# Residuals of a graph network added by accumulating DMAs, and lone groups shared out anew over the layers

## The diff under test

- Residuals: the loads into `res` and `iso_r` and VectorE's adds go. After VectorE's sum of a unit (`value`, two steps behind the load) GpSimd issues a DMA that reads the residual and adds it to the unit's buffer in place (`add_residual`); VectorE takes the statistics one step later in `spread`. The batch norm's constant is added on VectorE. There are 118 such DMAs of 1 MB: 23 connected units in each of layers 0, 2, 3 and 4, and 26 lone units in layer 0.
- Buffers: lone groups' two buffers change places from one group to the next (`value_of`, `kept_of`); `OWN` goes from 5 to 6, `GOT` from 6 to 7, `res` and `ED` go. Destination scores ride in the stored rows (264 columns for 260) and are no longer copied to `ED`.
- Steps: `load_steps` works out at which step SyncE loads a unit, and `gather_steps` does not place a gather before its buffer is free. The scatter and the norm come a step later.
- The share of lone units between connected ones is 0.75 times as large in layers 0 to 3 and twice as large in layer 4; a lone group's successor follows `LAG` steps behind it, not `LAG + 3`.

```diff
@@ schedule
-        turn[b] = (t + 1, g, n + LAG) if t < 4 else (0, g + FLY, n + LAG + 3)
+        turn[b] = (t + 1, g, n + LAG) if t < 4 else (0, g + FLY, n + LAG)
...
-            due += share + (n_levels[g] - 1 if t else 0)
+            due += (2 if t == 4 else 0.75) * share + (n_levels[g] - 1 if t else 0)
...
+        if v.t == 0 or (v.con and v.t > 1):
+            v.added = added
+            added += 1
+        chain = (v.con, v.b if v.con else v.g % FLY)
+        moved[chain] = moved.get(chain, 0) + (16 if v.t == 0 or (v.con and v.t > 1) else 0) + (128 if v.t == 4 else 0)
+        v.moved = moved[chain]
...
+def load_steps(units, lead, to_free, to_rows):
+    at, last = {}, {0: -lead}
+    for v in units:
+        if v and v.con:
+            last[v.t + 1] = v.s + to_rows
+    taken = {(v.t, v.g): v.s for v in units if v and not v.con}
+    for v in units:
+        if v and (v.con or v.t == 0):
+            step = v.s - lead
+            if v.con:
+                step = max(step, last[v.t])
+                if v.before:
+                    step = max(step, v.before.s + to_free)
+            elif v.g >= 3:
+                step = max(step, taken[2, v.g - 3] + to_free)
+            assert step <= v.s
+            at.setdefault(step, []).append(v)
+    return at
+
+def gather_steps(units, lead, GOT, to_sum):
+    jobs = [(v, k) for v in units if v and v.con and v.t for k in range(v.levels)]
+    steps, free = [], None
+    for v, k in reversed(jobs):
+        free = v.s - lead if free is None else min(v.s - lead, free - 1)
+        steps.insert(0, free)
+    at = {}
+    for n, (v, k) in enumerate(jobs):
+        if n >= GOT:
+            steps[n] = max(steps[n], jobs[n - GOT][0].s + to_sum)
+        if n:
+            steps[n] = max(steps[n], steps[n - 1])
+        at.setdefault(steps[n], []).append((v, k))
+    return at
...
-    RW = C + 4
-    MW = C + 8
+    RW = C + 8
...
-        OWN, GOT, RES, FLY, NORMS = 5, 6, 2, 3, 4
+        OWN, GOT, FLY, NORMS = 6, 7, 3, 4
-        TO_VALUE, TO_SCALE, TO_NORM, TO_PRODUCT, TO_TAKE = 2, 3, 4, 5, 6
-        LAG = TO_TAKE - TO_VALUE
+        TO_SUM, TO_SPREAD, TO_SCALE, TO_NORM, TO_PRODUCT, TO_TAKE = 2, 3, 4, 5, 6, 7
+        LAG = TO_TAKE - TO_SPREAD
-        gather_at = gather_steps(units, 3)
+        gather_at = gather_steps(units, 3, GOT, TO_SUM)
+        load_at = load_steps(units, 3, TO_PRODUCT, TO_PRODUCT)
...
-                            if v.t in WITH_RES:
-                                at_least(e, "res_used", v.r - RES + 1)
...
-                                landed(e.dma_start(res[v.r % RES][:], source), f"res_in{v.r % RES}")
...
-                            landed(e.dma_start(iso_r[b][:], xs_dram[:, v.g * NB:(v.g + 1) * NB, :]), f"iso_in{b}")
...
-                    def add_to_residual(v):
...
-                            done(tt(r[:], r[:], repeated(bn_add[:], NB), ALU.add), "res_more")
...
+                    def add_residual(v):
+                        if v is None or not (v.t == 0 or (v.con and v.t > 1)):
+                            return
+                        at_least(e, "summed", v.added + 1)
+                        if v.con:
+                            if v.t == 0:
+                                x = xs_dram[:, R0 + v.g * NB:R0 + (v.g + 1) * NB, :]
+                            else:
+                                kept_landed(e, con[KEPT[v.t - 2], v.g])
+                                x = x_dram[v.t - 1][:, v.g * NB:(v.g + 1) * NB, :]
+                            landed(e.dma_start(own[v.b][:, :, 0:C], x, accum_op=ALU.add), f"con_moved{v.b}")
+                        else:
+                            landed(e.dma_start(value_of(v)[:], xs_dram[:, v.g * NB:(v.g + 1) * NB, :], accum_op=ALU.add),
+                                   f"iso_moved{v.g % FLY}")
...
-                        add_to_residual(unit(s))
                         for v, k in gather_at.get(s, []):
                             gather(v, k)
+                        add_residual(unit(s - TO_SUM))
                         scatter(unit(s - TO_PRODUCT))
...
+                        if v.t == 0:
+                            if v.i < 2:
+                                at_least(e, "bn", 1)
+                            link(tt(o, o, repeated(bn_mul[:], NB), ALU.mult))
+                            done(tt(o, o, repeated(bn_add[:], NB), ALU.add), "summed")
+                        else:
+                            gathered(v)
+                            if v.t == 3:
+                                done(ts(o, o, 0.0, None, ALU.max), "summed")
+                            elif v.t > 1:
+                                e.sem_inc(sem("summed"), 1)
+
+                    def spread(v):
+                        if v is None:
+                            return
+                        if v.t == 0 or (v.con and v.t > 1):
+                            moved_here = v.moved - (128 if v.t == 4 else 0)
+                            at_least(e, f"con_moved{v.b}" if v.con else f"iso_moved{v.g % FLY}", moved_here)
...
                         take(unit(s - TO_TAKE))
-                        value(unit(s - TO_VALUE))
+                        value(unit(s - TO_SUM))
                         weigh(unit(s))
+                        spread(unit(s - TO_SPREAD))
                         shift(unit(s - TO_SCALE))
...
-                        e.activation(rows[v.k % 2][:, 2 * j:2 * j + 2, :], p[:, :, 0:RW], ACT.Copy)
-                        r = v.g * NB + 2 * j
-                        done(e.activation(ED[:, r:r + 2, :], p[:, :, RW:RW + 4], ACT.Copy), "rows")
+                        done(e.activation(rows[v.k % 2][:, 2 * j:2 * j + 2, :], p[:, :, 0:RW], ACT.Copy), "rows")
```

More of the change, by code:

```diff
@@ L32 @@
     g: int
+    s: int = 0
     i: int = 0
@@ L38 @@
     kept: int = 0
-    outs: int = 0
-    r: int = 0
+    moved: int = 0
+    added: int = 0
     w: int = 0
@@ L90, in schedule @@
         spaced.append(v)
-    i = k = r = w = job = pair = slot = row_pair = 0
+    i = k = added = w = job = pair = slot = row_pair = 0
     iso_slots = {True: 0, False: 0}
     holds = [None] * OWN
-    loads, kept, outs = [0] * OWN, [0] * OWN, [0] * OWN
-    for v in spaced:
+    loads, kept, moved = [0] * OWN, [0] * OWN, {}
+    for s, v in enumerate(spaced):
         if v is None:
             continue
-        v.i, v.pair, v.slot = i, pair, slot
+        v.s, v.i, v.pair, v.slot = s, i, pair, slot
         i += 1
@@ L130, in schedule @@
     return spaced
[L133 to L140, removed]
+def load_steps(units, lead, to_free, to_rows):
[28 more added lines that the diff above has]
+            steps[n] = max(steps[n], steps[n - 1])
+        assert steps[n] <= v.s
+        at.setdefault(steps[n], []).append((v, k))
     return at
@@ L235, in fast_path @@
         mult = sb("mult", [P, R])
-        WG = {t: sb(f"WG{t}", [P, KC, MW]) for t in range(1, 5)}
+        WG = {t: sb(f"WG{t}", [P, KC, RW]) for t in range(1, 5)}
         W4I = sb("W4I", [P, KC, C])
@@ L475, in _ @@
                     for t in range(1, 5):
-                        go(e.memset(WG[t][:, :, C:MW], 0.0))
+                        go(e.memset(WG[t][:, :, C:RW], 0.0))
                     at_least(e, "win_in", 16 * WIN_ROWS)
@@ L827, in _ @@
                             out_mm(n - 2)
-        OWN, GOT, RES, FLY, NORMS = 5, 6, 2, 3, 4
-        WITH_RES = (0, 2, 3, 4)
+        OWN, GOT, FLY, NORMS = 6, 7, 3, 4
         KEPT = (0, 2, 3)
-        TO_VALUE, TO_SCALE, TO_NORM, TO_PRODUCT, TO_TAKE = 2, 3, 4, 5, 6
-        LAG = TO_TAKE - TO_VALUE
+        TO_SUM, TO_SPREAD, TO_SCALE, TO_NORM, TO_PRODUCT, TO_TAKE = 2, 3, 4, 5, 6, 7
+        LAG = TO_TAKE - TO_SPREAD
         units = schedule(CON, ISO, n_levels, FLY, LAG, OWN)
         steps = len(units)
-        gather_at = gather_steps(units, 3)
+        gather_at = gather_steps(units, 3, GOT, TO_SUM)
+        load_at = load_steps(units, 3, TO_PRODUCT, TO_PRODUCT)
         con = {(v.t, v.g): v for v in units if v and v.con}
         iso = {(v.t, v.g): v for v in units if v and not v.con}
-        last_of = [max(v.i for v in units if v and v.con and v.t == t) for t in range(5)]
-        end_of = [next(v for v in units if v and v.i == last_of[t]) for t in range(5)]
         for b in range(XB):
@@ L848, in fast_path @@
         goes_on["got_in5"] = "mine_in", 16 * R
-        goes_on["out_con0"] = "theirs_in", 16 * len(fetches)
-        goes_on["out_con1"] = "win_in", 16 * WIN_ROWS
+        goes_on["con_moved0"] = "theirs_in", 16 * len(fetches)
+        goes_on["con_moved1"] = "win_in", 16 * WIN_ROWS
         second = ExitStack()
@@ L858, in fast_path @@
             got = [nb(f"got{i}", [P, NB, RW]) for i in range(GOT)]
-            res = [nb(f"res{i}", [P, NB, C]) for i in range(RES)]
             rows = [row0, nb("row1", [P, NB, RW])]
-            iso_v = [nb(f"iso_v{i}", [P, NB, C]) for i in range(FLY)]
-            iso_r = [nb(f"iso_r{i}", [P, NB, C]) for i in range(FLY)]
```

(75 more changed lines are left out.)

16 lines of the change are left out of this document (removed).

## The computation

```python
edge_index = jnp.stack([src, dst])
x = _layernorm(x + _L0_gnn_ref(x, src, dst, ...))          # segment sum, two matmuls, batch norm
x = _layernorm(x + _L1_gnn_ref(x, edge_index, ...))        # GAT of 4 heads, layer norm, relu, GAT of 1 head
x = _layernorm(x + _L2_gnn_ref(x, edge_index, ...))        # GAT of 4 heads, relu
x = _layernorm(x + _L3_gnn_ref(x, edge_index, ...))        # GAT of 4 heads
# GAT: h = x @ W; e = leaky_relu(es[src] + ed[dst]); softmax of e over the edges of a node; sum of h[src] * weight; + b
```

## The kernel as it stood

| | before |
|---|---|
| time, median of 3 runs | 5676.63 us (5673.0 to 5676.65) |
| the profiled execution, its time | 5674.67 us |
| its span in the trace | 5672.9 us |
| TensorE busy | 3644.7 us (64%) |
| VectorE busy | 3201.5 us (56%) |
| ScalarE busy | 2433.0 us (43%) |
| GpSimd busy | 3350.1 us (59%) |
| chain that ended last | POOL 19%, PE 16%, DVE 14%, issue 8%, ACT 4%, DMA 3% |

### One profiled run, no edit

One profiled execution on the slowest core, in us unless ns is written; L12 is line 12 of the kernel. 1 busy time (PEld: TensorE's weight loads), 2 busy tenths in 40 slices (PEclk: granted clock), 3 DMA queues, 4 the chain that ended last, 5 costly groups with the idle time before them and its releaser, 6 DMA issues.

```text
span 5672.9 us, 54526 instructions
## 1 busy us (share of the span) xinstructions
PE 3644.7 (64%) x18054; PEld 3012.4 (53%) x18054; DVE 3201.5 (56%) x5921; ACT 2433.0 (43%) x5395; POOL 3350.1 (59%) x2715
## 2 busy tenths in 40 slices
PE   5589968998856239967836858457587377314140
PEld 4477857887745137756625647345465256213130
DVE  4766412332212058857657577668586685665574
ACT  1133322332212017766736757445565366333242
POOL 3122576777777733338387176582583861786887
PEclk9799988999978669988968979778798688657565
DMA  3122224533344437756454378375685564544453
GB/s 120 52 89 89 92 65 111 128 123 114 110 109 103 76 126 268 275 145 204 111 162 131 124 239 249 105 226 180 186 290 134 192 216 133 193 160 106 160 153 111
DMA packets 293646, 845.64 MB, mean 149 GB/s; under 512 B 61444, under 2 KB 171150, under 8 KB 238830
## 3 DMA queue, kind: packets, MB, share of 16 engines
q1 hardware_dynamic: 158222, 547.93, 26.0%
q0 software_dynamic: 129088, 290.07, 22.9%
q10 hardware_dynamic: 6048, 4.07, 0.3%
HBM read 516.28 MB, written 325.58 MB: 148 GB/s over the span
## 4 chain that ended last, share of the span: by engine, by line
POOL 19%; PE 16%; DVE 14%; issue 8%; ACT 4%; DMA 3%; POOLq 0%; ACTq 0%; SPq 0%; DVEq 0%
POOL f_got L1005 12%; PE f_psum L1332 6%; PE f_psum L1344 6%; POOL out L1016 4%; DVE f_got L1130 3%; POOL out L1020 3%; DVE f_stats L1175 3%; DVE f_own L1133 2%; DVE f_own L1127 2%; PE f_psum L1321 2%; POOL f_iso_r L994 1%; DMA f_got<-fast_rows,f_pos 1%; ACT f_row L1275 1%; ACT f_xTs L1267 1%; DVE f_own L1156 1%
## 5 line engine op out<-in xcount | busy, mean ns | idle before, releaser
L1005 POOL DMA_INDIRECT f_got<-fast_rows,f_pos x1120 | 1450.4, 1295 | 1043.4 <-issue 599.2
L1332 PE MATMUL f_psum<-f_WG,f_xTs 128*128 128x264 f32 x2944 | 814.4, 410 | 200.9 <-ACT f_xTs L1267 146.9
L1344 PE MATMUL f_psum<-f_WG,f_xTs 128*128 128x256 f32 x2496 | 679.4, 405 | 229.3 <-ACT f_xTs L1267 147.7
L817 PE MATMUL f_psum<-f_W,f_hid 128*128 128x256 f32 x3136 | 732.4, 388 | 92.5 <-DVE f_z L654 92.5
L807 PE MATMUL f_psum<-f_xT,f_W 128*128 128x256 f32 x3136 | 751.5, 395 | 1.3 <-ACT f_xT L749 1.3
L1332 PEld LDWEIGHTS f_psum<-f_WG,f_xTs 128*128 128x128 f32 x2944 | 532.5, 202 | 341.6 <-ACT f_xTs L1267 163.8
L817 PEld LDWEIGHTS f_psum<-f_W,f_hid 128*128 128x128 f32 x3136 | 611.3, 195 | 183.4 <-issue 96.2
L386 POOL DMA_INDIRECT f_xg<-x,f_perm x392 | 387.6, 989 | 522.8 <-DVE f_perm L519 375.5
L807 PEld LDWEIGHTS f_psum<-f_xT,f_W 128*128 128x128 f32 x3136 | 612.9, 201 | 84.7 <-ACT f_xT L749 1.7
L1344 PEld LDWEIGHTS f_psum<-f_WG,f_xTs 128*128 128x128 f32 x2496 | 455.9, 204 | 340.3 <-ACT f_xTs L1267 162.1
L654 DVE COPY f_z<-f_psum 128x512 f32<-128x512 f32 x196 | 132.6, 688 | 890.4 <-PE f_psum L817 889.8
(11 more groups left out here) (234 smaller groups left out, 6145.0 us busy)
## 6 DMA issues: line engine op xcount, KB each, us to landing
fast_rows<-f_row SPq DMA_DIRECT2D x92, 1040.0 KB, 6.0
f_own<-fast_rows SPq DMA_DIRECT2D x92, 1040.0 KB, 8.6
f_res<-fast_x SPq DMA_DIRECT2D x92, 1024.0 KB, 8.0
fast_x<-f_own SPq DMA_DIRECT2D x69, 1024.0 KB, 5.8
fast_x<-f_xg SPq DMA_DIRECT2D x49, 1024.0 KB, 6.0
fast_h<-f_z SPq DMA_DIRECT2D x49, 1024.0 KB, 4.3
f_iso_v<-fast_h SPq DMA_DIRECT2D x26, 1024.0 KB, 4.7
f_iso_r<-fast_x SPq DMA_DIRECT2D x26, 1024.0 KB, 7.9
```

The costliest lines, as they stand in the source:

```text
L817: ins = e.matmul(psum[:, at:at + C], hid[n % 2][:, f, j * P:(j + 1) * P], W2[:, f, :], start=(f == 0), stop=(f == FC - 1))
L1005: landed(e.indirect_dma_start(got[n % GOT][:, j, :], None, rows_dram[v.t], by_index(pos[k][:, col:col + 1])), f"got_in{n % GOT}")
L1332: e.matmul(p[:, i * 512:i * 512 + MW], xT[n % 3][:, k, i * P:(i + 1) * P], WG[v.t + 1][:, k, :], start=(k == 0), stop=False)
L1344: e.matmul(p[:, at:at + C], xT[n % 3][:, k, i * P:(i + 1) * P], w, start=(k == 0), stop=False)
```

## Measured

The kernel needs nearly the same time, 0.45% more.

| | before | after |
|---|---|---|
| time, median of 5 runs | 5674.87 us (5670.53 to 5676.65) | 5699.69 us (5695.55 to 5705.11) |
| ratio, 95% interval | | 1.0045 (1.003 to 1.0059) |
| span of the profiled execution | 5672.9 us | 5693.8 us |

What follows compares the result with a forecast made beforehand. TensorE was taken to lead while layers multiply, GpSimd in the last layer. Shares -80, VectorE's adds -60, ScalarE -20, GpSimd +20 and the round trip +25 sum to -115 us: 5560 us, range 5400 to 5710.

Steps and rivals of the forecast that it cites:

- Moving ten lone units into the last layer: Layers 0 to 3 lose about 110 us where TensorE leads; the last layer gains 30 for scatters; net -80 us.
- VectorE's adds: Layers 2 and 4: VectorE loses 46 adds, 122 us; it leads nowhere for long, so half counts: -60 us.
- ScalarE's copies: ScalarE's copies to `ED` go, counted together with the shorter lone cycle: -20 us.
- GpSimd's adds against its issues: GpSimd loses adds of about 240 us and gains 118 issues of 180 to 350 us: +20 us.
- GpSimd's issue of an accumulating DMA: On GpSimd, each issue takes 1.5 to 3 us, judged from an accumulating gather of 128 rows at 1.54 us.
- The strongest way to the other side: An issue costs GpSimd 12 us, some 1,200 us net, a quarter on the path: 5,860 us; chance of slower 0.25.
- 33 units have little room: +25: Layer 0, 11 us a step: the new round trip of sum, issue, transfer and statistics adds 25 us.

## Looking back

### Why the prediction was wrong

The forecast was 5560 us, 115 us faster; measured was 5699.69, 25 us slower than before, inside the stated 5400 to 5710 but on the other side of the time before. One term of the sum was mis-sized, and it was the one that decides: the wait for the residual's round trip was priced at 25 us, in layer 0 alone, and cost 144 us, nearly all of it in the later layers.

The main cause: each residual is added by a DMA that GpSimd issues only after VectorE's sum, and VectorE needs the result one step later. Both engines work in order, so they wait for each other in turn, VectorE 622 us for the connected groups' landings and 193 us for the lone groups', GpSimd 683 us for the connected groups' sums. With the same 92 DMAs of the connected groups issued two steps earlier, off this round trip (the residual is then weighed with the rows, so this shows the cost and is no mend), VectorE's wait for them fell to 96 us and the kernel took 5556.04 us: where the DMAs stand costs 144 us (what the same DMAs cost by themselves is part of the -35 below).

The medians of the runs add up along one way (by differences; what the shares are worth depends on the rest, -85 in the kernel before and -60 in the changed one): before 5676; with the new shares alone 5591 (-85); with all the rest of the change too, but the residuals off the round trip, 5556 (-35); with them on it, as the change has it, 5700 (+144).

- Moving ten lone units into the last layer was forecast at -80 us. Measured alone in the kernel before: -85. That it came out right in size was luck, since its parts did not: by the traces the first four layers lost 256 us for the 110 forecast, because 18 lone units left them and not ten; the other eight went into the gaps between layers, where connected groups wait for the last rows of the layer before, and these gained 118 us, which the forecast did not have; the last layer gained 61 for the 30 forecast.
- VectorE's adds, ScalarE's copies and GpSimd's adds against its issues were forecast at -60, -20 and +20, -60 together. Measured, by difference: -35, with the buffers and load steps of the change and the lone groups' round trips in it. Busy time fell by 239 us on VectorE and 218 on GpSimd, so little of it was path. GpSimd's part had the wrong sign in busy time: 178 us of issues came for 241 us of adds.
- GpSimd's issue of an accumulating DMA was forecast at 1.5 to 3 us, 180 to 350 us in all. It takes 1.68 us for a connected group and 0.98 for a lone one, 178 us in all. The strongest way to the other side, an issue of 12 us, did not come about; the time went the other way by the term below.
- The step that failed: "33 units have little room: +25". The round trip (VectorE's sum, GpSimd's issue, a transfer of at least 8 us, then the statistics) was taken for a cost of layer 0, where a step is 11 us, and put at nothing elsewhere without a reason. But the wait comes in every layer that adds residuals: moving the connected groups' DMAs off it took 18, 54, 63 and 47 us from layers 0, 2, 3 and 4, and nothing from layer 1 (599 and 600 us), where connected groups add none; 22 us of this went to the gaps between layers. So +25 was near for layer 0, and the 164 us of the three later layers were left out. The transfer itself was not far off, 10.3 us in the median and 8.6 at the least. Two things were passed over. The issue has GpSimd's gathers and scatters ahead of it: in layers 2, 3 and 4, 31 of 69 issues came more than 3 us after their sum, up to 29 us. And "one step later" gives no full step of room: between a unit's sum and its statistics VectorE has only the statistics, weights and next sum of its neighbours to do, and GpSimd in turn waits for that next sum.
- With one step more for the landing, and the seventh buffer that this takes, the kernel took 5536.2 us (ratio 0.9759, 0.9743 to 0.9775). The seventh buffer alone, bought with one for the gathered rows, took 5749.43. So 213 us hang on that one step, though some of it may be room for other waits: layer 1, without such DMAs for connected groups, gained 37 us too. Even so VectorE still waited 461 us for landings.

Taken back by itself, the new share of the lone groups left the changed kernel at 5759.94 us, 60 us slower: the shares were not what lost. Not settled by a run is how much the lone groups' own 26 round trips cost, and which part of the -35 us is whose.

### What to carry to other kernels

An accumulating DMA saves an engine's add but turns it into a round trip over two more queues. Where the producer and the consumer of the value are the same in-order engine, the wait stands in the path unless the schedule leaves steps for it, so size it by its place in every stage, and give the landing (10 us here, plus what stands ahead of the issue, up to 29 us) a whole step of other work and the buffer that this needs. A fall in the busy time of several engines at once, with the span unchanged, can be a sign of engines that wait for each other in turn: look at both sides of a new semaphore.

### What the runs showed of the hardware that I had not expected

An add of VectorE stood still while GpSimd's add ran. In the kernel before, timeline:

```profile
2103.27 4.87 POOL L990 TENSOR_TENSOR f_res<-f_res,f_bn_add 128x2048 f32<-128x2048 f32 x1 [10.07 <-DMA f_res<-fast_x]
2103.82 6.47 DVE L1158 TENSOR_TENSOR f_own<-f_own,f_res 128x2048 f32<-128x2048 f32 x1
```

VectorE's add takes 2.29 us by itself. Begun inside GpSimd's, it ends 2.15 us after GpSimd's has (2103.82 + 6.47 against 2103.27 + 4.87): it took 4.2 us longer than by itself. So the mean of 2.657 us of this add in the kernel before, over its 69 runs, is 2.29 with some such cases in it, and small operations of VectorE suffered too: the sum of the statistics fell from 312 to 189 ns in the mean when GpSimd's adds were gone. In the second program of the kernel before, 30 instructions of VectorE took over 0.3 us, and over 15%, longer than the median of their group; all 30 overlap one of GpSimd's 49 adds, and together they lost 93 us. In the kernel after there is one, of 0.5 us. So a good part of VectorE's 239 us were not adds but stalls. The statistics, which read one SBUF input, were not touched: 82 of them began inside a GpSimd add and took 0.40 to 0.43 us, as always. This agrees with the Trainium skill, "SBUF — State Buffer", section "Who interferes with whom": a VectorE instruction with two SBUF inputs and a GpSimd instruction that reads SBUF contend, and the later one is blocked.

The other way round, GpSimd's gathers took twice as long beside VectorE's large operations with two SBUF inputs. In the kernel before, timeline:

```profile
3302.65 0.97 POOL L1005 DMA_INDIRECT f_got<-fast_rows,f_pos  x1 [0.30 <-issue]
...
3302.80 2.29 DVE L1127 TENSOR_TENSOR f_own<-f_own,f_weight 128x2048 f32<-128x2048 f32 x1
...
3303.92 2.00 POOL L1005 DMA_INDIRECT f_got<-fast_rows,f_pos  x1 [0.30 <-issue]
...
3305.01 2.28 DVE L1130 TENSOR_TENSOR f_got<-f_got,f_weight 128x2048 f32<-128x2048 f32 x1
```

Of the 1,120 gathers there, the 373 that began while VectorE was idle took at most 0.99 us, and the 100 that began inside VectorE's sum of gathered rows 2.02 us in the median. Over 1.2 us took 317, and 312 of these overlap such an operation; in the kernel after it was 201. So the gathers' 134 us were won because they met fewer of VectorE's large operations.

A 1 MB accumulating DMA of the connected groups never landed in under 8.6 us, where the trace has its landing. The Trainium skill, "DMA: Bandwidth & Descriptors", section "Anatomy of one DMA — SWDGE (gpsimd) path", fits 2.0 us plus bytes over 436 GB/s for a DMA from GpSimd, by which 1 MB would take an estimated 4.4 us; here, with an addition and beside other traffic, the measurement is 10.3 us in the median.
